# The clamps in front of a recurrence's four exponentials made by ScalarE instead of VectorE

**Profile.** How to read it: one execution, slowest core, us unless ns; L and a number is a source line. 1 busy time by engine, 2 the same in 40 slices (tenths; PEclk the granted TensorE clock), 3 DMA queues, 4 the chain that set the end, 5 groups by cost and what they waited for, 6 DMA issues and landing times.

```text
span 477.7 us, 11472 instructions
## 1 busy us (share of the span) xinstructions
PE 429.2 (90%) x4472; PEld 243.2 (51%) x4472; DVE 295.7 (62%) x810; ACT 360.8 (76%) x487; POOL 171.3 (36%) x166
## 2 busy tenths in 40 slices
PE   6996989999899999999999899999998698989981
PEld 5883223433454645546455444344344577776761
DVE  5799988814335334353253222467768999889984
ACT  2868979996688797887978999999992257766520
POOL 4069200030230320302300025777730778604771
PEclk8899889999999999999999989999999799999997
DMA  6302032179578788797881549233220677951122
GB/s 163 89 2 45 1 46 45 26 162 353 156 208 288 248 280 241 200 317 228 281 229 51 173 145 272 50 73 73 53 50 1 197 249 231 211 124 37 47 72 83
DMA packets 63504, 69.31 MB, mean 145 GB/s; under 512 B 16141, under 2 KB 40362, under 8 KB 63450
## 3 DMA queue, kind: packets, MB, share of 16 engines
q1 hardware_dynamic: 58724, 59.52, 40.0%
q0 software_dynamic: 4320, 8.86, 9.5%
q10 hardware_dynamic: 406, 0.20, 0.1%
HBM read 56.81 MB, written 9.11 MB: 138 GB/s over the span
## 4 chain that ended last, share of the span: by engine, by line
PE 40%; ACT 22%; DVE 19%; DMA 9%; issue 7%; POOL 1%; POOLq 0%; ACTq 0%; DVEq 0%
PE bank L1639 14%; ACT region_b L694 13%; PE scores L1625 6%; PE scores L1697 4%; DMA xn<-y_out,region_a 3%; PE scores L1685 3%; ACT xn L700 3%; PE bank L1707 2%; DMA y_rows<-y_out,region_a 2%; PE bank L1975 2%; ACT L694 2%; ACT region_b L762 2%; PE bank L1662 2%; ACT L700 2%; DMA region_a<-xn_rows,slot_token 1%
## 5 line engine op out<-in xcount | busy, mean ns | idle before, releaser
L694 ACT ACTIVATE region_b<-scores 128x1024 f32<-128x1024 f32 x256 | 241.3, 1052 | 36.4 <-PE scores L1625 35.6
L1639 PE MATMUL bank<-region_b 128*16 128x256 f32 x2048 | 139.6, 389 | 3.7 <-DVE av_out L985 3.5
L518 POOL DMA_INDIRECT region_a<-xn_rows,slot_token x32 | 32.5, 1015 | 156.2 <-DVE h_rows L1083 104.0
L1625 PE MATMUL scores<-region_b 32*128 32x512 f16 x512 | 71.9, 394 | 10.0 <-ACT region_b L694 6.9
L1639 PEld LDWEIGHTS bank<-region_b 128*16 128x16 f32 x2048 | 47.0, 96 | 60.9 <-issue 33.0
L1625 PEld LDWEIGHTS scores<-region_b 32*128 32x128 f16 x512 | 18.7, 91 | 70.0 <-ACT region_b L694 44.9
L537 POOL DMA_INDIRECT region_b<-xn_rows,slot_token x31 | 36.2, 1167 | 28.6 <-DVE slot_token L1276 18.9
L1083 DVE COPY h_rows<-scores 128x512 f32<-128x512 f32 x32 | 22.1, 691 | 24.7 <-PE scores L1685 24.7
L1099 DVE TENSOR_TENSOR slots_io<-bank,region_a 128x512 f32<-128x512 f32 x8 | 5.5, 691 | 51.0 <-PE bank L1707 51.0
L1685 PE MATMUL scores<-region_a,slots_io 128*64 128x512 f32 x128 | 32.8, 609 | 0.2
L1707 PE MATMUL bank<-region_a,xn 128*64 128x128 f32 x512 | 32.2, 280 | 0.4 <-issue 0.4
(11 more groups left out here) (294 smaller groups left out, 676.1 us busy)
## 6 DMA issues: line engine op xcount, KB each, us to landing
region_a<-in_L_ffn_w SPq DMA_DIRECT2D x64, 512.0 KB, 5.1
region_b<-w_both SPq DMA_DIRECT2D x31, 256.0 KB, 3.5
region_a<-in_L_ffn_b SPq DMA_DIRECT2D x17, 128.0 KB, 2.7
slot_out<-slots_io SPq DMA_DIRECT2D x8, 256.0 KB, 8.3
w_both<-region_a SPq DMA_DIRECT2D x2, 1024.0 KB
y_out<-region_b SPq DMA_DIRECT2D x7, 256.0 KB, 3.0
region_a<-in_L_attn_x SPq DMA_DIRECT2D x4, 256.0 KB, 4.4
xn_rows<-xn SPq DMA_DIRECT2D x1, 1024.0 KB, 5.1
```

The lines of the kernel that those rows point to most:

```text
L518: g.indirect_dma_start(ring_in[m % RING], None, xn_rows, bass.IndirectOffsetOnAxis(IDX[:, m:m + 1], 0), bounds_check=T - 1, oob_is_err=Tru ...
L694: a.activation(PR[:, n % PBUF, 2 * h:2 * h + 2, :], S[:, 2 * pair:2 * pair + 2, :], ACT.Exp, scale=SCALE).then_inc(s["exp_done"], 1)
L1625: last = mm(S[:, 2 * PAIR_OF[half] + j % 2], KT[head, hg, keys], QT[head, hg, BLK * c:BLK * c + BLK], start=True, stop=True)
L1639: last = mm(AV[32 * j:32 * j + VW, cols], VA[:, tile, HG * (g % NHG) + j, :], PR[:, st % PBUF, j, cols], start=(st == 0 and half == 0), st ...
```

**Starting point.**

| | before |
|---|---|
| time, median of 3 runs | 477.36 us |
| profiled execution: its time / its span | 479.45 us / 477.7 us |
| busy PE / ACT / DVE / POOL, share of the span | 90% / 76% / 62% / 36% |
| chain that ended last, share: PE / ACT / DVE / DMA | 40% / 22% / 19% / 9% |

**Reference program.**

```python
def step(carry, kv):
    aa, bb, pp = carry
    kt, vt = kv
    ww = u + kt
    p = jnp.maximum(pp, ww)
    e1 = jnp.exp(pp - p)
    e2 = jnp.exp(ww - p)
    y = (e1 * aa + e2 * vt) / (e1 * bb + e2)
    ww2 = pp + w
    p2 = jnp.maximum(ww2, kt)
    e1 = jnp.exp(ww2 - p2)
    e2 = jnp.exp(kt - p2)
    return ((e1 * aa + e2 * vt, e1 * bb + e2, p2), y)
...
x = x + _L1_attn_ref(xn, ...) + _L1_ffn_ref(xn, ...)   # the MoE: 8 experts, 2 for each token
```

**Modification.** The clamps (`max(.., 0)` and `min(.., 0)`) leave VectorE. ScalarE makes them from PM as rectifications with scale and bias, each in an operation of its own, and then the exponentials as before (now all with scale -1). A new column LAG is the negative of LEAD. The places of `state_exps` and `output_exps` in ScalarE's order stay; the waits are counted anew.

```diff
+            v.tensor_tensor(LAG[:], FIRST, WDEC[:], ALU.subtract)
...
             def state_exps(c):
-                act.wait_ge(s["d_ready"], 6 * c + 3)
+                if c:
+                    act.wait_ge(s["rw_ready"], c)
+                act.wait_ge(s["d_ready"], 2 * c + 2)
+                a.activation(D1, PM, ACT.Relu, bias=LEAD[:]).then_inc(s["d_exp"], 1)
+                a.activation(D2, PM, ACT.Relu, scale=-1.0, bias=LAG[:]).then_inc(s["d_exp"], 1)
+                act.wait_ge(s["d_exp"], 8 * c + 1)
                 a.activation(D1, D1, ACT.Exp, scale=-1.0).then_inc(s["d_exp"], 1)
-                act.wait_ge(s["d_ready"], 6 * c + 4)
-                a.activation(D2, D2, ACT.Exp).then_inc(s["d_exp"], 1)
+                act.wait_ge(s["d_exp"], 8 * c + 2)
+                a.activation(D2, D2, ACT.Exp, scale=-1.0).then_inc(s["d_exp"], 1)
 
             def output_exps(c):
-                act.wait_ge(s["d_ready"], 6 * c + 5)
+                a.activation(F1, PM, ACT.Relu).then_inc(s["d_exp"], 1)
+                a.activation(F2, PM, ACT.Relu, scale=-1.0).then_inc(s["d_exp"], 1)
+                act.wait_ge(s["d_exp"], 8 * c + 5)
                 a.activation(F1, F1, ACT.Exp, scale=-1.0).then_inc(s["d_exp"], 1)
-                act.wait_ge(s["d_ready"], 6 * c + 6)
-                a.activation(F2, F2, ACT.Exp).then_inc(s["d_exp"], 1)
+                act.wait_ge(s["d_exp"], 8 * c + 6)
+                a.activation(F2, F2, ACT.Exp, scale=-1.0).then_inc(s["d_exp"], 1)
...
                 now, new = slice(0, BLK), slice(1, BLK + 1)
+                if c:
+                    dve.wait_ge(s["d_exp"], 8 * c - 2)
                 scan(PP[:, new], NEGW[:].to_broadcast([P, BLK]), KX, PP[:, 0:1], ALU.add, ALU.max).then_inc(s["d_ready"], 1)
...
                 v.scalar_tensor_tensor(PM, KX, FIRST, PP[:, now], ALU.add, ALU.subtract).then_inc(s["d_ready"], 1)
-                dve.wait_ge(s["d_ready"], 6 * c + 2)
-                v.tensor_scalar(D1, PM, LEAD[:], 0.0, ALU.add, ALU.max).then_inc(s["d_ready"], 1)
-                v.tensor_scalar(D2, PM, LEAD[:], 0.0, ALU.add, ALU.min).then_inc(s["d_ready"], 1)
-
-            def time_mix_first(c):
-                v.tensor_scalar(F1, PM, 0.0, None, ALU.max).then_inc(s["d_ready"], 1)
-                v.tensor_scalar(F2, PM, 0.0, None, ALU.min).then_inc(s["d_ready"], 1)
```

More of the change, by code:

```diff
@@ L297, in build @@
         NEGW = sb("neg_w", [P, 1])
+        LAG = sb("lag", [P, 1])
         ps = [ctx.enter_context(nc.psum_tensor(f"bank{i}", [P, 512], F32)) if i in (4, 7) else None for i in range(8)]
@@ L707, in keys @@
                 if c:
-                    act.wait_ge(s["d_ready"], 6 * (c - 1) + 2)
+                    act.wait_ge(s["d_ready"], 2 * (c - 1) + 2)
                 act.wait_ge(s["rvk_ps"], 3 * c + 1)
@@ L1288, in time_mix @@
                 now, new = slice(0, BLK), slice(1, BLK + 1)
+                if c:
+                    dve.wait_ge(s["d_exp"], 8 * c - 2)
                 scan(PP[:, new], NEGW[:].to_broadcast([P, BLK]), KX, PP[:, 0:1], ALU.add, ALU.max).then_inc(s["d_ready"], 1)
-                dve.wait_ge(s["d_ready"], 6 * c + 1)
+                dve.wait_ge(s["d_ready"], 2 * c + 1)
                 v.scalar_tensor_tensor(PM, KX, FIRST, PP[:, now], ALU.add, ALU.subtract).then_inc(s["d_ready"], 1)
-                dve.wait_ge(s["d_ready"], 6 * c + 2)
-                v.tensor_scalar(D1, PM, LEAD[:], 0.0, ALU.add, ALU.max).then_inc(s["d_ready"], 1)
-                v.tensor_scalar(D2, PM, LEAD[:], 0.0, ALU.add, ALU.min).then_inc(s["d_ready"], 1)
-            def time_mix_first(c):
-                v.tensor_scalar(F1, PM, 0.0, None, ALU.max).then_inc(s["d_ready"], 1)
-                v.tensor_scalar(F2, PM, 0.0, None, ALU.min).then_inc(s["d_ready"], 1)
             def time_mix_states(c):
@@ L1302, in time_mix_states @@
                 new = slice(1, BLK + 1)
-                dve.wait_ge(s["d_exp"], 4 * c + 2)
+                dve.wait_ge(s["d_exp"], 8 * c + 4)
                 dve.wait_ge(s["vx_sb"], c + 1)
@@ L1311, in time_mix_out @@
                 now = slice(0, BLK)
-                dve.wait_ge(s["d_exp"], 4 * c + 4)
+                dve.wait_ge(s["d_exp"], 8 * c + 8)
                 v.tensor_tensor(T1, F2, VX, ALU.mult).then_inc(s["vx_used"], 1)
@@ L1457, in _ @@
             time_mix(0)
-            time_mix_first(0)
             attention_rows(NC - 1)
@@ L1468, in _ @@
             time_mix(1)
-            time_mix_first(1)
             mixed(0)
@@ L1479, in _ @@
             time_mix(2)
-            time_mix_first(2)
             mixed(1)
@@ L1485, in _ @@
             time_mix(3)
-            time_mix_first(3)
             mixed(2)
```

**Predicted.** The prediction took ScalarE's finish of the last expert group, which releases the store before the gathers, as the bound. Its terms, 0.5 + 0.5 + 0.1 + 1.35, came to about plus 2.4 us, giving 479.8 us, range 477.5 to 481.8.

**Effect.** Slower: a run takes 1.3% more time than it did.

| | before | changed |
|---|---|---|
| time, median | 478.59 us (4 runs) | 484.46 us (4 runs) |
| ratio, 95% interval | | 1.0132 [1.0097, 1.0167] |
| profiled execution: its time / its span | 479.45 / 477.7 us | 484.17 / 482.4 us |
| busy DVE / ACT | 295.7 / 360.8 us | 289.6 / 368.9 us |

The changed kernel is slower by about 1.3% (this ratio and those further down are not quotients of the medians, from which they differ by up to 0.2%). VectorE lost 6.1 us of busy time and ScalarE took up 8.1 us, as the edit says; the question is what of it reached the end.

A forecast was written before the change was run, and what follows sets the result against it.

The forecast's parts named there:

- 2.4 us of loss: Sum over the sparse layer's span: 0.5 + 0.5 + 0.1 + 1.35, about plus 2.4 us.
- ScalarE's place in the queue: Sparse layer: what counts is when ScalarE finishes the last expert group, which releases the store ahead of the row gathers.
- VectorE's 1.52 us per quarter: VectorE's queue: four operations per quarter removed, 1.52 us, not coming back because VectorE waits there for other engines.
- Quarter 2: Third visit: ScalarE does not wait for VectorE; four added operations, 2.08 less 0.73 us idle before the eviction: plus 1.35.
- Quarter 1: Wait ends 0.5 us earlier, two rectifications of 1.04 us precede the expert ones: plus 0.5; output pair plus 0.1.
- Quarter 0: Four extra operations push the first group of blocks back by more than TensorE can make up: estimated 0.5 us more.
- Each clamp was priced at 0.52 us: ScalarE: four added rectifications per quarter at the spacing of back-to-back exponentials, 0.52 us each, 2.08 us in all.
- Quarter 3: Comes after the store and lies beside the gathers: adds 0.
- The way to the other side: First two quarters: VectorE's 1.52 us gained in both, ScalarE's additions fall into idle time: about 476.4 us.

The follow-up runs named there:

- three gaps filled: Changed kernel plus identity turns on TensorE ahead of the first, fourth and eighth groups' down products (twelve, fifteen, sixteen): 483.58 us, ratio 1.0097 to before.

**Why the prediction was wrong.**

The forecast was 479.8 us, slower by half a per cent, in a range of 477.5 to 481.8; measured were 484.46 us, 1.32% over before, with a second set of runs at 1.54%. The direction was right. The forecast had 2.4 us of loss where the medians show 5.9 and 7.8, half of it or less. Another 1.2 us of the miss is the kernel before, which was taken at 477.36 us and measured 478.59 beside the changed kernel.

In what follows a quarter is 512 tokens of the recurrence, a group is a set of expert blocks of the sparse layer that TensorE multiplies up and then down, and lag is how much later than in the kernel before a point comes, counted from ScalarE's first eviction of that layer.

The main cause of the loss: ScalarE's added operations stand in one queue with the evictions and rectifications that TensorE waits for. They delay the last store of the sparse layer by 3.5 us, and the gap that quarter 0's operations open on TensorE ahead of the first group's down product leaves that product at a granted clock of 0.50, 1.2 GHz, instead of 1.00, 2.4 GHz (3.63 and 3.78 us for 2.05), which costs 1.6 us in one trace and 3.0 in the other. With that gap filled by twelve idle turns on TensorE (products with the identity, whose results are overwritten), and nothing else changed, the product took 2.05 us and the delay of the first gather went from 5.16 and 6.50 us to 3.53. The medians of whole runs, 484.46 and 486.73 us without the turns and 484.12 with them, go the same way, but show the size less sharply.

Point by point:

- That ScalarE's place in the queue, and not VectorE, sets the end, and that VectorE's 1.52 us per quarter does not come back: right. In the changed kernel VectorE stood 0.92 us waiting for ScalarE's exponentials in quarter 0 and 5.00 us in quarter 2.
- Quarter 2, four added operations of 0.52 us on ScalarE less the 0.73 us that it had been idle before an eviction, 1.35 us: 1.34 measured between groups 7 and 8. The step is right, and the close number is in part luck: the four cost 0.18 us more than priced, and about as much more was absorbed.
- Quarter 1, 0.5 us for the pair of clamps ahead of the fourth group's rectifications and 0.1 for the pair behind them: 0.27 and 0.42 by the traces. The sum is about right by luck, with the two parts off in opposite ways. With quarter 0 left on VectorE the lag at the fourth group was 0.8 us.
- Quarter 0, "I estimate 0.5 more" for pushing the first group back, is the step that failed first: the lag was 1.49 us at the first group and it stayed, 1.50 us at the third group with the clock's fall filled away. No row stood behind the estimate; it took it that TensorE would make up most of the push. But TensorE stood idle for 0.51 us at most ahead of the down products of groups 2 and 3. The one slack further on was ScalarE's wait of 0.84 us for VectorE in quarter 1. With quarter 0 alone changed, 0.9 us of lag went there; in the changed kernel quarter 1's own two clamps, 2 x 0.61 us, used it up (ScalarE comes to them at 403.39 us without a wait).
- The step that was not in the prediction at all: TensorE's clock. The sum went by ScalarE's spacing as if TensorE's durations were fixed. The kernel before had just 0.21 us of gap at the place and ran the product at 1.00; with 1.68 and 1.58 us in the two traces of the changed kernel, and 1.76 us with quarter 0 alone changed, it ran at 0.50. In the two traces with quarter 0 left on VectorE and quarters 1 to 3 changed it took 1.97 and 2.04 us.
- Each clamp was priced at 0.52 us, the spacing of the exponentials. The two with a bias column are spaced 0.61 us (378.91 to 379.52), 0.18 us more per quarter. The Trainium skill (ScalarE: Activation LUTs, section "What ACT_TABLE_LOAD costs") says that a bias given as a column adds about 93 ns to an operation; the trace agrees, with 0.09 us.
- Quarter 3, beside the gathers, was put at 0. The gathers' issue took 32.08 us before and 32.45 and 32.50 in the changed kernel's traces, but 31.56 to 32.93 in the others; no cost of quarter 3 shows beyond that spread.
- The way to the other side, 476.4 us, does not follow from what was named for it: 477.36 less twice 1.52 is 474.3.

What stays open: the medians lie 0.7 to 1.3 us further above before than the distances in the traces of the changed kernel do, and 1.7 and 1.0 us with one and with three gaps filled (5.2 and 5.4 us, against 3.5 and 4.4); with quarter 0 alone changed they lie 1.3 us less far (2.2 against 3.5). Single runs of the kernel before spread from 476.85 to 482.87 us, and each kernel but the changed one has a single trace. So it is not shown that the product of the kernel before never falls to the slower clock, and in which of the untraced runs the clock fell elsewhere can't be read.

**What to carry to other kernels.**

Moving work from an engine that is less loaded in sum to one that hands work to TensorE step by step should be priced by what stands behind it in that engine's queue, not by busy shares: 2.3 us of operations ahead of one handover cost 1.5 us, of which nothing had come back two groups later. Then look at the gap that the delay opens on TensorE, and at the granted clock in the rows behind it. A slack further down the chain counts once: the 0.84 us here could absorb part of quarter 0's delay or quarter 1's own operations, but not both. And look for idle time of the engine just ahead of the place: ScalarE was idle for 12.86 us before the eviction behind which quarter 0's operations stood, and their input was ready 3.2 us before it. What moving them ahead of it would give was not run.

**What the runs showed of the hardware.**

- Gaps of 1.58 to 1.76 us ahead of the first group's down product went with a product at 1.2 GHz in three traces, in the two of the changed kernel from a clock at 2.4 GHz ahead of the gap, with quarter 0 alone changed from one at 1.2 GHz; yet gaps of 1.70 and 1.97 us ahead of the fourth group's left it at 2.4 GHz, as did 2.16 us ahead of the eighth's, and 2.76 us ahead of the fourth's did not. So the length of the gap alone does not tell it.
- The fall lasts beyond the product that it hits: the clock was back at 1.00 by 389.4 us in one trace of the changed kernel, and still at 0.50 at 390 to 392 us in the other, at a cost of 1.6 and 2.9 us to the next group. The same page of the Trainium skill (TensorE: Matmul & The Clock Gate, section "What's actually happening") says that how many matmuls run at the slower clock before it rises varies from run to run.
- Twelve turns that compute nothing, in a gap that had to be waited out anyway, bought these 1.6 to 2.9 us: here idle work on TensorE was cheaper than none.
